# Linear attention on one core: the first half of the query copies moved ahead of the squares of the preceding tile's output

### What does this kernel compute?

```python
def step(S, inp):                       # one chunk of 64 tokens, 8 heads
    bq, bk, bv, bg = inp
    Bc = jnp.cumsum(bg, axis=1)
    Blast = Bc[:, -1]
    eBlast = jnp.exp(Blast)
    q_exp = bq * eBlast[:, None]
    k_exp = bk * jnp.exp(Blast[:, None] - Bc)
    S_new = eBlast[..., None] * S + jnp.einsum('bchd,bche->bhde', k_exp, bv)
    O_inter = jnp.einsum('bchd,bhde->bche', q_exp, S_new)
    ...
    P = jnp.einsum('bjmhd,bjnhd->bjmnh', sq * jnp.exp(sb), sk * jnp.exp(-sb))
    P = jnp.where(tril[None, None, :, :, None], P, 0.0)   # blocks of 16 tokens
    intra = P.sum(axis=2)[..., None] * sv
    return (S_new, O_inter + intra.reshape(B, CH, H, DV))
...
x = o + g
mu = x.mean(-1, keepdims=True)
var = jnp.mean((x - mu) ** 2, axis=-1, keepdims=True)
x = (x - mu) * jax.lax.rsqrt(var + EPS) * ln_w + ln_b
return jax.nn.silu(x).reshape(B, T, VD) @ Wo
```

### Which lines change?

For tiles 1 to 6 ScalarE copies the first half of the queries ahead of the preceding tile's squares and the second half behind them. Ahead of the first copy it now waits for o_ps, TensorE's read of qS for the preceding tile; before, the wait for the centred output covered this. Tile 0 has no square, and tile 7 has a program of its own that is not touched.

```diff
                 decay(n + 1)
                 if n:
+                    act.wait_ge(sems["o_ps"], n)
+                queries(n, 0)
+                if n:
                     square_y(n - 1)
-                for hb in range(2):
-                    queries(n, hb)
+                queries(n, 1)
                 values_blocks(n)
                 values_gates(n)
```

### Where does the old version spend its time?

One profiled execution on the slowest core, in us unless ns is written; L12 is line 12 of the kernel. 1 busy time (PEld: TensorE's weight loads), 2 busy tenths in 40 slices (PEclk: granted clock), 3 DMA queues, 4 the chain that ended last, 5 costly groups with the idle time before them and its releaser, 6 DMA issues.

```text
span 347.9 us, 9138 instructions
## 1 busy us (share of the span) xinstructions
PE 310.3 (89%) x3810; PEld 201.1 (58%) x3810; DVE 247.6 (71%) x586; ACT 174.0 (50%) x322; POOL 44.2 (13%) x67
## 2 busy tenths in 40 slices
PE   0899999999999988999699979989999999866967
PEld 0376788696979776964354545556455334432524
DVE  5954677778777597879959483887898579772271
ACT  1248958574765746564414624436645556341150
POOL 4000301010101100030000228950000000000000
PEclk9999999999999999999879999999999999995899
DMA  6990000000000000000000000000000000000101
GB/s 212 320 336 7 4 2 5 2 2 4 3 4 4 2 2 2 5 3 2 0 0 3 0 0 3 0 4 0 3 2 3 4 1 2 0 0 0 62 0 60
DMA packets 7135, 9.27 MB, mean 27 GB/s; under 512 B 1220, under 2 KB 5956, under 8 KB 7096
## 3 DMA queue, kind: packets, MB, share of 16 engines
q1 hardware_dynamic: 7096, 8.70, 7.6%
HBM read 7.59 MB, written 1.05 MB: 25 GB/s over the span
## 4 chain that ended last, share of the span: by engine, by line
PE 60%; DVE 22%; ACT 10%; issue 5%; DMA 1%; POOL 1%; SPq 0%; DVEq 0%; ACTq 0%; POOLq 0%
PE bank L399 10%; PE bank L556 8%; PE bank L568 7%; PE bank L663 7%; PE bank L645 6%; PE bank L675 3%; PE bank L605 3%; PE bank L431 2%; ACT scratch L832 2%; PE bank L390 2%; PE bank L344 2%; DVE scratch L1307 2%; PE bank L358 2%; DVE region L1315 1%; PE bank L469 1%
## 5 line engine op out<-in xcount | busy, mean ns | idle before, releaser
L556 PE MATMUL bank<-xnT,W 128*128 128x512 f16 (+1 forms) x192 | 45.0, 387 | 5.4 <-DVE xnT L1131 3.7
L1382 DVE TENSOR_REDUCE nmx<-bank 128x4 f32<-128x1024 f32 x32 | 37.6, 1213 | 13.9 <-PE bank L645 13.7
L998 ACT ACTIVATE scratch<-bank 128x512 f32<-128x512 f32 x64 | 33.6, 599 | 24.1 <-PE bank L663 24.1
L568 PE MATMUL bank<-W,region 128*128 128x256 f16 x192 | 29.9, 310 | 7.7 <-DVE region L1315 6.1
L556 PEld LDWEIGHTS bank<-xnT,W 128*128 128x128 f16 (+1 forms) x192 | 18.3, 101 | 29.8 <-issue 7.7
L923 ACT ACTIVATE scratch<-bank 128x512 f32<-128x512 f32 (+1 forms) x24 | 14.3, 595 | 40.3 <-PE bank L556 40.3
L399 PE MATMUL bank<-xnT,Wq 128*128 128x128 f32 x256 | 31.8, 279 | 2.0 <-DVE scratch L1223 2.0
L399 PEld LDWEIGHTS bank<-xnT,Wk 128*128 128x128 f32 x256 | 31.0, 196 | 3.1 <-ACT scratch L859 1.8
L399 PE MATMUL bank<-xnT,Wk 128*128 128x128 f32 x256 | 32.1, 280 | 0.7 <-ACT scratch L859 0.7
L663 PE MATMUL bank<-region 32*128 32x512 f32 x128 | 31.7, 631 | 0.8 <-ACT region L972 0.8
L399 PEld LDWEIGHTS bank<-xnT,Wq 128*128 128x128 f32 x256 | 30.0, 192 | 4.0 <-DVE scratch L1223 3.5
(11 more groups left out here) (152 smaller groups left out, 532.3 us busy)
## 6 DMA issues: line engine op xcount, KB each, us to landing
Wk<-in_wk SPq DMA_DIRECT2D x1, 1024.0 KB, 6.7
Wq<-in_wq SPq DMA_DIRECT2D x1, 1024.0 KB, 7.0
out<-Xe SPq DMA_DIRECT2D x8, 128.0 KB, 1.7
region<-in_w1t SPq DMA_DIRECT2D x1, 704.0 KB, 8.6
region<-in_w2t SPq DMA_DIRECT2D x1, 704.0 KB, 9.8
region<-in_w3t SPq DMA_DIRECT2D x1, 640.0 KB, 10.5
Xe<-in_x SPq DMA_DIRECT2D x4, 128.0 KB, 2.2
Xe<-in_x SPq DMA_DIRECT2D x1, 512.0 KB, 3.8
```

Of the source, the lines that this page charges most:

```text
L556: last = nc.tensor.matmul(bank[0:r, up_bank(g) + j, :], w[:, k, m * P:m * P + r], xp[:, k, c * HT:(c + 1) * HT], start=(k == 0 and part == ...
L568: last = nc.tensor.matmul(bank[:, 6 + t % 2, 0:D], hp[0:r, m, t * P:(t + 1) * P], W3[0:r, m, :], start=(m == 0 and part == 0), stop=(m == ...
L998: nc.scalar.activation(prob[:, u % SLOTS, s % 2, :], bank[:, SCORE_BANKS[s], :], ACT.Exp, scale=HD ** -0.5).then_inc(sems["prob_in"], 1)
L1382: nc.vector.tensor_reduce(to[:, 2 * pair:2 * pair + 2, half, :], bank[:, b0:b0 + 2, :].rearrange("p j (i k) -> p j i k", i=2), AX_X, ALU.m ...
```

### How fast was the old version?

| what | before |
|---|---|
| median of three runs | 349.39 us (348.49 to 350.19) |
| the profiled execution | 349.65 us, span 347.9 us |
| TensorE matmuls | 310.3 us, 89% of the span |
| VectorE | 247.6 us, 71% |
| ScalarE | 174.0 us, 50% |
| GpSimd | 44.2 us, 13% |
| chain that ended last | PE 60%, DVE 22%, ACT 10%, issue 5% |

### What happened to the run time?

Run time went down by 0.62%.

| what | before | after |
|---|---|---|
| median of 8 runs each | 348.50 us (348.24 to 350.19) | 346.67 us (344.98 to 347.79) |
| ratio of the times | | 0.9938, 95% interval 0.9913 to 0.9963 |
| the profiled execution | 349.65 us, span 347.9 us | 346.41 us, span 344.6 us |
| mean granted clock of the profiled execution | 0.975 | 0.980 |

The kernel became faster by 1.8 us by the medians and by 2.2 us by the ratio (0.0062 of 348.50). The median before is lower here than in the first table, because five more runs were added to its three.

What follows compares the result with a forecast made beforehand. The prediction took a ring of TensorE, ScalarE and VectorE, held by VectorE at the centring, as the bound; three tiles at 0.75 and one at 0.5 save 2.75 us, lasting to the end: 346.7 us, range 345.7 to 348.3.

Steps and rivals of the forecast that it cites:

- The copy fits into the idleness: Linear-attention loop, ScalarE: the copy of the first query half fits into 4.00 us of idleness before the centring.
- VectorE's wait of 1.04 us: After the centring: VectorE, idle 1.04 us before the change, can go on at once.
- TensorE could not take all of it: TensorE cannot take the full 1.04 us: key transposes follow the value projection, and the next projection needs ScalarE's turned keys.
- The tiles that gain: Four tiles gain, 2.75 us in all; not the sixth, where ScalarE waits 0.61 us for the value projection, nor the second.
- The seventh was put at 0.5 us: The last of the four gaining tiles, held by VectorE's normalising and then ScalarE, saves 0.5 us.
- three tiles at 0.75 us each: Three of the four gaining tiles in the linear-attention loop save 0.75 us each.
- ScalarE's later work starts only about 0.48 us earlier: Behind the square, the second half's copy follows directly, so ScalarE's later work starts about 0.48 us earlier.
- its own 0.5 to 0.8 us: The predicted saving for a tile that pays, between 0.5 and 0.8 us.
- The 2.6 us of TensorE's idle time ahead of the block products: TensorE's idle time before the block products, 2.6 us, said to agree in size with the 2.75 us sum.
- The outcome that the prediction named as the strongest against it: A shifted later stage loses more to TensorE's clock than four tiles give, ending near 351 us; slower was given 0.04.

### Why was the prediction right in direction, and its sum too large?

**The main cause.** The first half of the query copies went into time in which ScalarE idled, and this shortened two chains behind the square at once. One is the decayed queries, the block products and the matmul of the next gate, which TensorE's program has ahead of the next tile's keys; its block products came 0.97 to 1.00 us sooner. The other is ScalarE's own way to the turned keys, the transposed keys whose copying frees the bank for the next keys; it became shorter by about 0.48 us in most tiles. The next keys come behind both, and before the change the two were level within 0.22 us in the third to fifth tiles. The runs show it. With a spare copy on ScalarE that made its way as long as before ("ScalarE kept long") the kernel took 349.21 us; with VectorE and TensorE held until both halves were there ("readers kept late") it took 349.27 us; the kernel before beside them took 348.84 us. Only both together gave time, 1.95 us in the stretch from the second tile's exponentials to the eighth's. With the change and, beyond it, the copy of values and gates moved behind the turned keys ("gates' copy later"), it took 344.04 us, since that shortened the chain that was then the last. For the fourth tile, in us after the start of the square:

| what starts | before | change | ScalarE kept long | readers kept late | gates' copy later |
|---|---|---|---|---|---|
| copies of the turned keys (ScalarE) | 2.99 | 2.52 | 3.04 | 2.52 | 2.15 |
| the gate's matmul (TensorE) | 3.41 | 2.40 | 2.41 | 3.40 | 2.41 |
| the next keys (TensorE) | 3.84 | 3.15 | 3.67 | 3.83 | 2.84 |

The start of the next keys is in every column the later of two: the turned keys and 0.63 us, or the gate's matmul and 0.43 us (before 3.62 and 3.84, with the change 3.15 and 2.83). The column of the change is read from these rows of its timeline:

```profile
81.54 0.42 ACT L801 ACTIVATE ysq<-yb 128x256 f32<-128x256 f32 x1 [2.31 <-DVE yb L1107]
...
82.34 0.76 ACT L849 ACTIVATE vbd<-bank 64x256 f32<-64x256 f32 x2
...
83.94 0.59 PE L378 MATMUL bank<-Wg2s,uS 99*128 99x512 bf16 x2
84.06 1.06 ACT L859 ACTIVATE scratch<-bank 128x512 f32<-128x512 f32 x2
```

The profile's chain of waits says the same of this tile. Before, it goes by VectorE's decayed queries and TensorE's block products (start, duration, engine and what it writes):

```profile
84.28 0.61 DVE scratch L1229
...
84.93 0.76 PE bank L486 x50
...
86.25 1.79 PE bank L399 x16
```

With the readers kept late it goes the same way; with the change, and with ScalarE kept long, it goes by ScalarE's copies; and with the gates' copy later it goes by the block products again.

**What held.** The copy fits into the idleness: in the fifth tile ScalarE waited 1.22 us for the read of the state, copied, and still idled 2.18 us until the centring. VectorE's wait of 1.04 us is gone. TensorE could not take all of it, because the turned keys hold the next keys, as the prediction said. The tiles that gain were named rightly: the sixth, where ScalarE waits for the value projection, changed by 0.01 us and the second got nothing. The seventh was put at 0.5 us and gave 0.47.

**The step that was mis-sized.** The prediction put three tiles at 0.75 us each; they gave 0.59, 0.57 and 0.46. It had both chains, and said that ScalarE's later work starts only about 0.48 us earlier, but took a value near the top of its own 0.5 to 0.8 us and gave no row for it. I had taken TensorE's later start as the measure, and what the turned keys allow is less. The 2.6 us of TensorE's idle time ahead of the block products, said to agree with the sum, was no check: it fell by 2.1 us, but the idle time ahead of the keys grew by 1.1 us. In the chain of waits after the change, the fourth tile runs on ScalarE alone from the square to the next keys:

```profile
81.86 0.58 ACT scratch L836
82.44 0.27 ACT vbd L849
...
83.12 0.60 ACT vgS L854
...
84.15 0.49 ACT scratch L859
...
84.69 2.05 PE bank L399 x16
```

One copy taken out of that row is worth the distance between two starts, 81.86 to 82.34 or 0.48 us, though each copy is shown with 0.58 to 0.60. The Trainium skill says in "Perfetto Trace Analysis", section "Optimizing Scalar/DVE Operations", that the write-acknowledgement part of an instruction's profiled latency overlaps with the next instruction. The trace agrees in that the next copy starts after 0.48 us of the 0.58; which part overlaps it does not show.

Some 0.1 us comes on top. Before, the gate's matmul held the next keys 0.22 us beyond the turned keys (3.84 less 3.62), and that is gone; but 0.11 us of it is lost again, because the keys' first weights were loaded under the gate's matmul before (weights at 85.88, first matmul at 86.09) and behind the wait now (both at 84.69), so that from the keys' first matmul to the exponentials it is 4.24 us and not 4.13. For the fourth tile this makes 0.47 and 0.22 less 0.11, or 0.58 us, beside the 0.57 measured. In the fifth tile the copy of the values comes only behind its projection, and 0.34 and 0.1 remain. With the sizes measured the four tiles sum to 2.09 us and not 2.75; with the second and sixth, 0.13 and 0.01 us longer, the stretch shows 1.95. That the predicted 346.7 lies on the measured 346.67 is luck: the sum was about 0.7 us too large, and the base was 0.9 us lower, 348.50 with more runs and not 349.39.

The error came back in an expectation: for the kernel with the spare copy I counted on a slack of 0.35 us a tile between turned keys and next keys in the kernel before, and on 1.1 us of the saving to stay. By the matmuls the slack was 0.22 us; 0.11 us of it is lost behind the wait, as above, and the spare copy is 0.04 us longer than the one that it stands for. That leaves 0.07 us, and the third and fourth tiles gave 0.06.

**After the six tiles.** The saving stays: the second feed-forward layer's first down projection starts 2.27 us earlier (2.21 at the eighth tile, of which 0.14 was there ahead of the first moved copy and is not the change's). Then the two profiled executions part by another 1 us for a reason of their own. The outcome that the prediction named as the strongest against it, a later stage that loses more to TensorE's clock than the tiles give, did not come: in the profiled executions the projection became 0.97 us shorter. The timelines show that projection, before and then after; the windows, in the same order, give length, busy time of PE, PEld, DVE, ACT and POOL, granted clock, DMA share and GB/s.

```profile
318.85 8.67 PE L568 MATMUL bank<-W,region 128*128 128x256 f16 x48 [2.09 <-DVE region L1315]
```

```profile
316.58 7.70 PE L568 MATMUL bank<-W,region 128*128 128x256 f16 x48 [2.09 <-DVE region L1317]
```

```profile
317.00:320.00 3.00, 1.15 (x6) 0.85 (x7) 1.28 (x2) 0.91 (x2) 0.00 (x0) 0.50 0.00 0
320.00:323.00 3.00, 3.00 (x15) 1.61 (x14) 0.42 (x1) 0.00 (x0) 0.00 (x0) 0.50 0.00 0
323.00:326.00 3.00, 3.00 (x20) 1.54 (x19) 0.42 (x1) 0.00 (x0) 0.00 (x0) 0.75 0.17 60
```

```profile
314.00:317.00 3.00, 0.91 (x7) 0.41 (x5) 1.28 (x2) 1.11 (x2) 0.00 (x0) 1.00 0.00 0
317.00:320.00 3.00, 3.00 (x17) 1.71 (x16) 0.42 (x1) 0.00 (x0) 0.00 (x0) 0.56 0.00 0
320.00:323.00 3.00, 3.00 (x22) 1.75 (x21) 0.63 (x2) 0.00 (x0) 0.00 (x0) 0.87 0.27 89
```

The same 48 matmuls take 8.67 or 7.70 us, each time behind 2.09 us of idle TensorE. Before, the granted clock is at 0.5 (1.2 GHz) when they start and comes back to full (2.4 GHz) between 323 and 326 us; after, it is at full when they start, falls to 0.5 between 317 and 320 us and comes back between 320 and 323. With the spare copy and with the readers late the clock is at 0.5 at their start, as before, and they took 8.77 and 8.88 us; with the gates' copy later it is at full, and they took 7.68. The 8 runs after spread from 344.98 to 347.79 us, and the two fastest have a mean clock of 0.985 against 0.98 in the six others. That the changed tiles decide this point is not shown, so how much of the 2.2 us in the whole time comes from the clock stays open.

### What carries over to other kernels?

When an instruction is moved off a wait, follow every chain that stood behind it to the point where they meet, and measure each to that point: here two chains met within 0.2 us, and shortening one was worth nothing that could be timed. The gain of the move goes by the chain that ends last after it: in the fourth tile the two were cut by 1.00 and 0.47 us, and the tile gained 0.57. The next thing to move stands on the chain that is now the last (here the gates' copy ahead of the turned keys, worth about 2.1 us more in the six tiles). Measure such a change over the stretch that it acts on, since a spread of 2.8 us between runs hides the tiles' tenths.

### What did the runs show of the hardware?

In five profiled executions the same down projection, in a stage that none of these edits touches, lasted from 7.68 to 8.88 us: 8.67 to 8.88 in the three where the granted clock was at 0.5 when it began, 7.68 and 7.70 in the two where it was at full. The Trainium skill, "TensorE: Matmul & The Clock Gate", Part 1 ("The HAM clock gate"), says that with matmuls back to back the point at which the clock rises differs from run to run. The 8 runs after agree in that their mean clocks, 0.98 to 0.985, and their times, 344.98 to 347.79 us, differ; at which point the clock rose in each of them is not shown.
